# Weighing V in two column tiles, one per kv head, with a new instruction order

**Profile.** How to read it: one execution, slowest core, us unless ns; L and a number is a source line. 1 busy time by engine, 2 the same in 40 slices (tenths; PEclk the granted TensorE clock), 3 DMA queues, 4 the chain that set the end, 5 groups by cost and what they waited for, 6 DMA issues and landing times.

```text
span 110.4 us, 1959 instructions; the slowest of 8 cores (96.4 to 110.4 us)
## 1 busy us (share of the span) xinstructions
PE 99.8 (90%) x687; PEld 77.1 (70%) x687; DVE 57.1 (52%) x247; ACT 43.4 (39%) x105; POOL 33.8 (31%) x67
## 2 busy tenths in 40 slices
PE   5796998914999999999999999999999999999990
PEld 2184655814998879999998786473355387999990
DVE  0002028539987012848376993387103864998462
ACT  4000011418586145344431434158395224890130
POOL 7500000204535009551836930001006107500840
PEclk9999999998555555555555555699999999999999
DMA  3999899832000000001000000000000000000000
GB/s 35 228 312 309 273 274 218 174 120 94 2 3 6 0 0 0 0 0 27 0 6 3 3 9 18 0 0 0 3 6 0 0 0 0 0 6 0 0 0 27
DMA packets 2073, 5.95 MB, mean 54 GB/s; under 512 B 1088, under 2 KB 1184, under 8 KB 1680
## 3 DMA queue, kind: packets, MB, share of 16 engines
q1 hardware_dynamic: 2064, 5.84, 19.9%
HBM read 5.61 MB, written 0.07 MB: 52 GB/s over the span
## 4 chain that ended last, share of the span: by engine, by line
PE 70%; DMA 17%; DVE 5%; SPq 4%; issue 1%; ACT 1%; DVEq 0%
DMA WR<-in_w_exp 17%; PE bank L1044 11%; PE bank L844 8%; PE bank L1114 6%; PE bank L1071 6%; PE bank L1009 5%; PE bank L1029 4%; PE bank L969 3%; PE bank L947 3%; PE bank L924 3%; PE bank L926 2%; PE bank L913 2%; PE bank L1050 2%; PE bank L933 2%; PE bank L993 2%; PE bank L956 2%
## 5 line engine op out<-in xcount | busy, mean ns | idle before, releaser
L844 PE MATMUL bank<-zeros 128*128 128x128 bf16 x134 | 15.2, 266 | 0.0
L1044 PE MATMUL bank<-PR,VA 128*33 128x384 f32 (+2 forms) x36 | 12.7, 481 | 0.0
L844 PEld LDWEIGHTS bank<-zeros 128*128 128x128 bf16 x134 | 10.7, 122 | 0.6 <-issue 0.2
L717 DVE TENSOR_REDUCE MXC<-bank 128x1 f32<-128x512 f32 (+3 forms) x15 | 7.7, 550 | 5.0 <-PE bank L1009 4.0
L876 PE MATMUL bank<-X,G 128*64 128x256 f32 x64 | 9.1, 449 | 1.0 <-DMA X<-in_x 1.0
L529 ACT ACTIVATE PR<-bank,bias 128x384 f32<-128x384 f32 (+2 forms) x18 | 8.4, 530 | 2.6 <-PE bank L1029 2.3
L876 PEld LDWEIGHTS bank<-X,G 128*64 128x64 f32 x64 | 5.6, 164 | 4.0 <-issue 1.6
L354 POOL TENSOR_TENSOR WL<-WR,WH 128x341 fp32r<-128x341 f32 x8 | 7.2, 922 | 3.5 <-ACT WH L450 3.5
L550 ACT ACTIVATE SI<-bank,bias 114x288 f32<-114x288 f32 (+1 forms) x12 | 5.7, 503 | 5.6 <-PE bank L1071 5.4
L1071 PE MATMUL bank<-FT,WH 128*114 128x288 f32 (+5 forms) x30 | 7.7, 294 | 0.0
L361 POOL TENSOR_TENSOR H<-H,BB 128x192 f32<-128x192 f32 x3 | 1.9, 617 | 18.4 <-DVE BB L607 16.5
(11 more groups left out here) (176 smaller groups left out, 214.4 us busy)
## 6 DMA issues: line engine op xcount, KB each, us to landing
X<-in_x SPq DMA_DIRECT2D x2, 1088.0 KB, 9.3
WR<-in_w_exp SPq DMA_DIRECT2D x2, 682.2 KB, 17.2
W<-in_w SPq DMA_DIRECT2D x1, 684.0 KB
cst<-in_consts SPq DMA_DIRECT2D x1, 452.0 KB, 12.1
small<-in_w_small SPq DMA_DIRECT2D x1, 403.0 KB, 13.9
Wt<-in_w_tok SPq DMA_DIRECT2D x1, 315.0 KB
HO<-H SPq DMA_DIRECT2D x3, 24.0 KB, 1.9
DO<-D SPq DMA_DIRECT2D x3, 24.0 KB, 1.8
```

Of the source, the lines that this page charges most:

```text
L717: ve.tensor_reduce(MXC[:, t, i:i + 1], bank[banks["max", t, i][0]][:, 0:w], AX.X, ALU.max, negate=True).then_inc(z["s_max"], 1)
L844: pe.matmul(unread[:, 0:P], zeros[:, 0:P], zeros[:, 0:P], start=True, stop=True)
L1044: pe.matmul(y[0:YROWS, q0:GW], VA[:, j, :], PR[:, u, q0:GW], start=(j == 0), stop=(j == GT * n + GT - 1)).then_inc(z["pv_done"], 1)
```

**Timings so far.**

| what | value |
|---|---|
| median of 3 runs | 112.92 us (112.91 to 112.93) |
| profiled execution, its time | 112.18 us |
| its span on the slowest core (7) | 110.4 us |
| spans of cores 0 to 7 | 103.4, 109.8, 109.0, 99.6, 100.1, 110.3, 96.4, 110.4 us |
| their mean granted TensorE clock | 0.884, 0.782, 0.765, 0.931, 0.881, 0.776, 0.964, 0.799 |
| PE busy on core 7 | 99.8 us (90%) |
| chain that ended last | PE 70%, DMA 17% (`WR<-in_w_exp`), DVE 5% |
| of it `weigh` (L1044), products on zeros (L844) | 11%, 8% |

**Task.**

```python
q = (h @ wq.T).reshape(Bx, Tx, NH, HD).transpose(0, 2, 1, 3)    # NH 4, HD 16
k = (h @ wk.T).reshape(Bx, Tx, NKV, HD).transpose(0, 2, 1, 3)   # NKV 2
v = (h @ wv.T).reshape(Bx, Tx, NKV, HD).transpose(0, 2, 1, 3)
...
k = jnp.repeat(k, NREP, axis=1)                                 # NREP 2
v = jnp.repeat(v, NREP, axis=1)
scores = jnp.einsum('bhtd,bhsd->bhts', q, k) / jnp.sqrt(jnp.float32(HD))
...
att = jax.nn.softmax(scores, axis=-1)
y = jnp.einsum('bhts,bhsd->bhtd', att, v).transpose(0, 2, 1, 3).reshape(Bx, Tx, Cx)
x = x + y @ wo.T
```

**Patch.**

`VA` now holds two blocks of 32 columns per key tile, one per kv head: 16 of V, the rest ones. `weigh` issues two products per step, each at its own column tile of TensorE with that kv head's 32 columns as stationary operand and only its two query heads' columns moving, to rows 0-31 and 32-63 of the bank. The result has 64 rows by 192 columns instead of 33 by 384. `w_out` takes two calls of 64 rows by 130 columns in place of four of 33 rows by 65. `ORDER` is a new list; its products on zeros are 94 in 12 entries (9, 10, 12, 11, 2, 2, 16, 9, 6, 9, 7, 1), where they were 134 in 23 (5, 21, 6, 11, 8, 5, 3, 4, 2, 3, 4, 4, 4, 2, 2, 6, 2, 8, 8, 5, 5, 5, 11).

```diff
-YROWS = KVW + 1
+VCOL = 32
+YROWS = NKV * VCOL
...
-        VA = sb("VA", [P, TILES, YROWS])
+        VA = sb("VA", [P, TILES, NKV, VCOL])
...
-            po.memset(VA[:, :, KVW:YROWS], 1.0)
+            po.memset(VA[:, :, :, HD:VCOL], 1.0)
...
-                ac.activation(YS[:, n, :].rearrange("p (h t q) -> p t h q", t=GT, h=NH),
-                              bank[banks["y", n]][0:YROWS, 0:GW].rearrange("p (t h q) -> p t h q", t=GT, h=NH), ACT.Copy).then_inc(z["y_cp"], 1)
+                ac.activation(YS[:, n, :].rearrange("p (g t q) -> p t g q", t=GT, g=HPK),
+                              bank[banks["y", n]][0:YROWS, 0:GW // NKV].rearrange("p (t g q) -> p t g q", t=GT, g=HPK), ACT.Copy).then_inc(z["y_cp"], 1)
...
-                pe.matmul(y[0:YROWS, q0:GW], VA[:, j, :], PR[:, u, q0:GW], start=(j == 0), stop=(j == GT * n + GT - 1)).then_inc(z["pv_done"], 1)
+                weights = PR[:, u, :].rearrange("p (t k x) -> p t k x", t=GT, k=NKV)
+                for kv in range(NKV):
+                    ins = pe.matmul(y[VCOL * kv:VCOL * (kv + 1), q0 // NKV:GW // NKV], VA[:, j, kv, :], weights[:, q0 // P:GT, kv, :],
+                                    start=(j == 0), stop=(j == GT * n + GT - 1), tile_position=(0, VCOL * kv))
+                ins.then_inc(z["pv_done"], 1)
...
-                for h in range(NH):
-                    ins = pe.matmul(dst[0:OG, (C + 1) * h:(C + 1) * (h + 1)], YS[:, n, OG * h:OG * h + OG], WoZ[:, h, :], start=True, stop=True)
+                for g in range(HPK):
+                    o = dst[0:OG, NKV * (C + 1) * g:NKV * (C + 1) * (g + 1)]
+                    ins = pe.matmul(o, YS[:, n, OG * g:OG * g + OG], WoZ[:, NKV * g:NKV * (g + 1), :].rearrange("p k c -> p (k c)"), start=True, stop=True)
                 ins.then_inc(z["w_o"], 1)
```

**Predicted.** TensorE, busy without a gap from about 28 to 90 us on the slowest cores, was taken as the bound. 112.9 less 5.0 (V), 0.9 (output), 1.5 (order), plus 0.4 (waits) gave 105.9; predicted 106.0 us, range 101.5 to 110.5.

**After the run.** Faster: a run takes 5.9% less time than it did.

The changed kernel took 108.45 us (median of 10 runs, 105.67 to 111.39) against 112.92 us (10 runs, 112.06 to 114.41): ratio 0.941, 95% interval 0.922 to 0.959. In a later set of runs it was 110.67 us against 113.56 us: ratio 0.9725, interval 0.966 to 0.979. The ratios leave disturbed executions out, the medians do not, and no ratio is given where too few undisturbed ones are left.

A forecast was written before the change was run, and what follows sets the result against it.

The forecast's parts named there:

- TensorE bounds the stretch from 28 to 90 us: Slowest cores: TensorE busy without a gap there, so attention PE time removed comes off the end if ScalarE's exponentials keep up.
- V: two column tiles stream side by side: Weighing V: two pairs of 192-column passes, 0.43 us a step in place of 0.76; 5.0 us in all.
- The token taps: Passes already in two column tiles: 64 of 256 columns cover 9.1 us, 0.142 us each, against 0.25 at V's rate.
- Output product: After V: eight passes in 0.82 us become four of about 0.13 us, 0.3 us off three times, 0.9 us.
- Order: First qkv product to scores: about 14 fewer products on zeros at 0.107 us, 1.5 us off; new waits cost 0.4 us.
- The wait for the expert weights: Gap around 20 to 27 us, where the experts' weights land: claimed to stay; 0.4 us allowed for new waits.
- Sum: Whole kernel: 112.9 - 5.0 - 0.9 - 1.5 + 0.4 = 105.9 us.
- The way to the other side: Work behind 70 us: half clock lasting some 15 us further costs about 8 us, giving 114 us; chance of slower 0.10.

**Why the prediction was right, and where a size was off.**

The main cause of the gain is that the two kv heads' V products stream side by side in two column tiles. With the same products, order and widths put in one column tile the 72 passes occupied TensorE for 11.8 us; in two, 6.3 us. On cores with a like clock history the span was 107.8 us in one tile (where ScalarE also copies the result in two instructions and not one) and 102.5 and 103.3 us in two. The time of the slowest core, which is the metric, kept only part of it: in one set of runs the kernel before took 113.56 us, the one with both products in one column tile 112.10 us, the changed kernel 110.67 us. So about half of the 2.9 us there came with the tiles, and the intervals of the two ratios to before (0.977 to 0.992 and 0.966 to 0.979) just overlap.

Five kernels on cores that were at half clock from the twenties to about 71 us give the parts (span, first and last start of V, length of that stage):

| kernel | span | V stage |
|---|---|---|
| before | 110.4 us | 68.2 to 87.9, 19.7 us |
| new order alone | 108.4 us | 68.8 to 85.5, 16.7 us |
| all of the change, but both V products in one column tile | 107.8 us | 67.6 to 85.1, 17.5 us |
| column tiles and two output calls, old order | 106.1 us | 68.2 to 83.0, 14.8 us |
| all of the change | 102.5 us | 67.5 to 79.7, 12.2 us |

Each row is one core. Cores with such a history end between 109.0 and 110.4 us in the execution before and between 101.1 and 105.0 us in the one after, so differences of about 1 us between rows say little.

**TensorE bounds the stretch from 28 to 90 us, so PE time taken out comes off the end.** Right up to about 77 us, and only in part behind it. On like cores 7.9 us came off the span, and the part behind the last V product stayed 22.5 to 23.1 us long. But between 76.9 and 84.4 us the chain that ended last now has 6.5 us of VectorE and ScalarE work, where before it had 3.0, and TensorE idles for 0.9 us from 80 to 85 us.

**V: two column tiles stream side by side, 0.43 us a step for 0.76, 5.0 us in all.** The mechanism and the price of a step are right: 0.42 us. The total was sized low as time on TensorE and high as time off the end together with the output product: V occupied TensorE for 12.7 us before and 6.3 us after, 6.4 less, but the tiles and the output calls together, forecast at 5.9 us, took 4.9 us off the V stage with the old order (19.7 to 14.8) and 4.5 with the new (16.7 to 12.2). The token taps, which already ran as two column tiles, gave the price before the change was made. The Trainium skill, TensorEngine Tiling (Array Packing), Key Properties, says that different tiles can run weight loads and products in parallel; the 11.8 against 6.3 us agree.

**Output product: 0.3 us three times.** Too large: 0.82 us became 0.61, 0.2 three times. A pass of 130 columns cost 0.15 us on the chain, and not the 0.13 that the rate of the 384-column passes gives. Unforeseen was that ScalarE's copy of the result fell from 0.484 to 0.322 us, as 192 columns are copied and not 384.

**Order: 1.5 us for fewer products on zeros, less 0.4 for new waits.** This term was mis-sized, and in part for another reason than forecast. The order was worth 2.0 us with the old V product (110.4 to 108.4) and 3.6 with the tiles (106.1 to 102.5). Ahead of the first V product only 0.7 us came off. The wait for the expert weights, forecast to stay, left the chain, and the first projection of the attention began at 25.3 us and not 27.2; 14 fewer products on zeros stood behind it, as forecast. But other products had been moved there, at half clock: those for the row maxima take 5.7 us of that part of the chain against 3.8, and a product that prepares weights, which had run at 17.6 us, takes 1.04 us. Inside the V stage the order took 3.0 us with the old product (19.7 to 16.7) and 2.6 us with the tiles (14.8 to 12.2). What each move is worth by itself was not separated.

**Sum: 7.0 us off the slowest core, 105.9 us.** On like cores 7.9 us came off. On the slowest core it was 4.5 us in the first runs (108.45 us) and 2.9 us when both kernels were run again (110.67 us). The step that failed is an assumption of the sum: that the clock's course on the slowest core would stay as it was. In the profiled execution of the second set one core stood at half clock until 77 us and again from 87 to 97, and ended at 110.0 us, while a core with the full clock from 72 us on ended at 103.3 us; two more had a granted clock of 0.81 behind 70 and 77 us and ended at 106.0 and 108.4 us. The time fell inside the range because the range was wide enough for that. That the parts came out near the sum on like cores is partly luck: V and its output gave less than forecast there, and the order more.

**The way to the other side: half clock lasting 15 us longer, 114 us.** It did not happen to the changed kernel, but something of its size did to both halves of it in most executions. Column tiles with the old order took 116.3 us, the new order alone 117.4 us, against 113.5 us before; their slowest cores, at 114.2 to 116.9 us, had a mean clock of 0.675 to 0.711. From that clock they were at half clock for 66 to 75 us where core 7 before was for 45; this is an estimate, as none of these executions was traced, and it holds if they had no third level. Column tiles with the new order only up to 40 us and the old one behind it (the mixed order) took 118.1 us, and there the trace shows it: half clock from 23 to 92 us on the slowest core, 113.1 us long. So the two halves did well on the metric only together. On like cores they took 2.0 and 4.3 us off alone and 7.9 us together.

What decides when the clock returns stays open. It is not that PE has nothing to do: in the kernel with the mixed order one core was busy for 40.00 of 40 us at half clock. The Trainium skill, TensorE: Matmul & The Clock Gate, section on the HAM clock gate, says that activity releases the throttle; by that the clock would have come back early in such a stretch, and it did not. Busy in these rows counts latency too, so they do not show how dense the activity was.

**What to carry to other kernels.**

Where a stationary operand holds two blocks (here V of two kv heads) and each block serves only half of the moving columns, it is worth giving each block its own column tile, here 32 columns wide: half the columns per pass, and the passes side by side. Price it by a group of the same kernel that already runs so. But read the metric by core: a gain on the typical core reaches the slowest one only if the new instruction stream does not make the half clock last longer there, so try each half of a change alone and look at clocks by window and core, not at one core's chain.

**What the runs showed of the hardware that was not expected.**

- Half clock lasts long beside a busy PE, mostly 41 to 51 us: 27 to 71 us in the kernel before, 45 to 85 us on one core with tiles and the old order, 26 to 91 us with the mixed order. Starts and ends differ between cores that run the same program.
- A third level exists beside half and full clock: when the changed kernel was run again, two cores of one die had a granted clock of 0.81 from 70 and 77 us to the end of their work, while two others of the same die had 1.00.
- Two passes in different column tiles cost 0.09 us each in a dense stretch where one column tile costs 0.18, though the median length of a pass is 326 ns in both: the length of a record says nothing about its price.
- A product that opens an accumulation in a bank also affects other columns of the same rows in it: with two opening products there the output was wrong, with one, and nothing else changed, it was right.
